# A sixteen-layer kernel: the first projections of the next stage executed at the end of the one before, another order of the 16-head units, and the norm's last steps on VectorE

**Profile.** The page is one execution under the profiler, slowest core; times in us unless marked ns, Lnnn a source line. Parts: engine busy times, 40 slices in busy tenths (PEclk is TensorE's granted clock), DMA queues, the critical chain, the costliest instruction groups (busy, mean ns, idle before and its releaser), DMA issues. The chain is left out here.

```text
span 3187.5 us, 40136 instructions
## 1 busy us (share of the span) xinstructions
PE 2986.1 (94%) x15070; PEld 1793.0 (56%) x15070; DVE 1373.9 (43%) x3111; ACT 1113.0 (35%) x1988; POOL 588.8 (18%) x821
## 2 busy tenths in 40 slices
PE   7989999889999999999999999999999999989756
PEld 3443455644465555556666666656776778644413
DVE  6758424576144114212233333333333332277497
ACT  3635414446132113111433433323333332236432
POOL 2020012120002222222000000023333331120163
PEclk9999999999999999999999999999999999999989
DMA  3021000030102331322100000000000000120131
GB/s 84 27 58 50 25 23 26 7 72 6 48 11 76 88 101 44 89 84 81 42 11 10 14 12 22 1 31 12 15 16 11 16 32 12 37 62 22 59 125 60
DMA packets 70507, 129.25 MB, mean 41 GB/s; under 512 B 15918, under 2 KB 43920, under 8 KB 70048
## 3 DMA queue, kind: packets, MB, share of 16 engines
q1 hardware_dynamic: 68396, 125.12, 13.2%
q10 hardware_dynamic: 1920, 1.57, 0.4%
HBM read 99.55 MB, written 1.54 MB: 32 GB/s over the span
## 5 line engine op out<-in xcount | busy, mean ns | idle before, releaser
L186 POOL TENSOR_SCALAR shift<-mv 128x1 f32<-128x1 f32 (+1 forms) x98 | 21.8, 223 | 1465.9 <-DVE scale L171 1465.7
L2289 DVE TENSOR_TENSOR L1f_inner<-L1f_ps_up,L1f_gate 128x512 f32<-128x512 f32 x96 | 66.4, 691 | 362.3 <-PE L1f_ps_up L2188 362.2
L1537 ACT ACTIVATE L2b_tanh<-L2b_ps_scores,L2b_inverse 128x512 f32<-128x512 f32 x192 | 110.6, 579 | 303.4 <-PE L2b_ps_scores L1495 303.4
L2270 ACT ACTIVATE L1f_gate<-L1f_ps_gate 128x512 f32<-128x512 f32 x96 | 57.4, 597 | 399.7 <-PE L1f_ps_gate L2169 399.7
L1134 ACT ACTIVATE L0f_weights<-L0f_ps_scores 128x1024 f32<-128x1024 f32 (+1 forms) x192 | 149.8, 812 | 111.1 <-PE L0f_ps_scores L966 84.1
L2152 POOL TENSOR_TENSOR L1f_inner<-L1f_inner,L1f_weight 128x512 f32<-128x512 f32 x96 | 119.2, 1266 | 365.8 <-DMA L1f_weight<-combine 350.6
L1504 PEld LDWEIGHTS L2b_ps_out<-L2b_v,L2b_weights 128*128 128x128 f32 x1152 | 141.3, 193 | 33.7 <-issue 28.4
L1942 ACT ACTIVATE L2a_probs<-L2a_ps_scores,L2a_negmax 128x512 f32<-128x512 f32 (+7 forms) x128 | 95.1, 743 | 172.3 <-DVE L2a_negmax L1976 172.3
L1495 PE MATMUL L2b_ps_scores<-L2b_q,L2b_k 128*128 128x512 f32 (+3 forms) x384 | 147.4, 487 | 1.0 <-DVE L2b_q L1597 0.8
L1504 PE MATMUL L2b_ps_out<-L2b_v,L2b_weights 128*128 128x129 f32 x1152 | 143.7, 277 | 2.9 <-POOL L2b_weights L1413 2.8
L1839 PE MATMUL L2a_ps_scores<-L2a_k,L2a_q 128*128 128x512 f32 (+3 forms) x384 | 145.2, 487 | 0.0
(11 more groups left out here) (639 smaller groups left out, 6274.1 us busy)
## 6 DMA issues: line engine op xcount, KB each, us to landing
L1f_w<-in_L1f_w SPq DMA_DIRECT2D x32, 384.0 KB, 3.8
L1f_weight<-combine SPq DMA_DIRECT2D x32, 384.0 KB, 4.5
L1f_weight<-combine SPq DMA_DIRECT2D x32, 256.0 KB, 4.7
scan_spread_b<-bc SPq DMA_DIRECT2D x16, 512.0 KB, 4.5
scan_spread_c<-bc SPq DMA_DIRECT2D x16, 512.0 KB, 3.9
L0f_qs<-L0f_part SPq DMA_DIRECT2D x96, 64.0 KB, 2.6
experts_early<-in_L1f_w SPq DMA_DIRECT2D x16, 384.0 KB, 3.6
L2a_early<-in_L2a_w SPq DMA_DIRECT2D x16, 384.0 KB, 3.1
```

What stands on the lines that cost most here:

```text
L1537: nc.scalar.activation(tanhs[u % 3][:, at:], ps_scores[u % 3][:, at:], ACT.Tanh, scale=inverse[e][:, NT + kt:NT + kt + 1]).then_inc(capped, 1)
```

**Old kernel.**

| | before |
|---|---|
| time, median of 3 | 3194.51 us (3187.84 to 3197.19) |
| profiled execution, its own time / span | 3189.21 us / 3187.5 us |
| PE busy | 2986.1 us (94%) |
| PEld busy | 1793.0 us (56%) |
| DVE busy | 1373.9 us (43%) |
| ACT busy | 1113.0 us (35%) |
| POOL busy | 588.8 us (18%) |
| mean granted clock of TensorE | 0.983 |

**Task.**

```python
x = x + _L0_attn_a_ref(_layernorm(x, axis=-1), ...)   # 16 heads of 16
x = x + _L0_ffn_ref(_layernorm(x, axis=-1), ...)      # 16 heads of 16, then a gated part
x = x + _L0_attn_b_ref(_layernorm(x, axis=-1), ...)   # normalises its input a second time
x = x + _L0_ffn_ref(_layernorm(x, axis=-1), ...)
x = x + _L1_attn_a_ref(_layernorm(x, axis=-1), ...)   # linear attention
x = x + _L1_ffn_ref(_layernorm(x, axis=-1), ...)      # 32 experts
x = x + _L1_attn_b_ref(_layernorm(x, axis=-1), ...)   # scan
x = x + _L1_ffn_ref(_layernorm(x, axis=-1), ...)
x = x + _L2_attn_a_ref(_layernorm(x, axis=-1), ...)   # 16 heads of 128
x = x + _L2_ffn_ref(_layernorm(x, axis=-1), ...)      # gated, ternary weights
x = x + _L2_attn_b_ref(_layernorm(x, axis=-1), ...)   # 16 heads of 128, capped scores
x = x + _L2_ffn_ref(_layernorm(x, axis=-1), ...)
x = x + _L3_attn_a_ref(_layernorm(x, axis=-1), ...)   # 16 heads of 16
x = x + _L3_ffn_ref(_layernorm(x, axis=-1), ...)      # low-rank experts
x = x + _L3_attn_b_ref(_layernorm(x, axis=-1), ...)   # state space scan
x = x + _L3_ffn_ref(_layernorm(x, axis=-1), ...)
```

**Change tried.** PSUM becomes one tensor of eight banks, and a stage hands a pair of banks over to the next one. At 17 ends of stages PE executes the next stage's first two projections of the half of the tokens that is ready (`begin`), where matmuls of zeros stood, and the next stage skips them. The 16-head stages order their units anew. For the one boundary with the doubled norm POOL keeps two powers, and DVE does the rest in three instructions (`find_shift`).

```diff
+    def begin(self, pe, n, bank, half=0):
+        if self.first is None:
+            return False
+        if self.loads:
+            pe.wait_ge(self.coming, 16 * len(self.loads))
+        if not self.first(n, bank, half):
+            return False
+        self.begun.add((n, half))
+        return True
...
         pool.tensor_tensor(scale, scale, root, ALU.pow).then_inc(done, 1)
         pool.tensor_tensor(shift, variance, root, ALU.pow).then_inc(done, 1)
-        pool.wait_ge(done, n + 1)
-        pool.tensor_scalar(scale, scale, 1e-8, None, ALU.mult).then_inc(done, 1)
-        pool.wait_ge(done, n + 3)
-        pool.tensor_tensor(scale, scale, shift, ALU.add).then_inc(done, 1)
-        pool.wait_ge(done, n + 4)
-        pool.tensor_tensor(scale, scale, inverse, ALU.pow).then_inc(done, 1)
-        pool.wait_ge(done, n + 5)
-        pool.tensor_tensor(shift, mean, scale, ALU.mult).then_inc(self.turned_mean, 1)
-        pool.wait_ge(self.turned_mean, g + 1)
-        pool.tensor_scalar(shift, shift, -1.0, None, ALU.mult).then_inc(self.shifted, 1)
+
+    def find_shift(self, dve, g):
...
+        dve.wait_ge(self.scaled, 2 * (g + 1))
+        dve.scalar_tensor_tensor(scale, scale, 1e-8, shift, ALU.mult, ALU.add).then_inc(self.inverted, 1)
+        dve.wait_ge(self.inverted, 2 * g + 1)
+        dve.reciprocal(scale, scale).then_inc(self.inverted, 1)
+        dve.wait_ge(self.inverted, 2 * g + 2)
+        dve.scalar_tensor_tensor(shift, core.mv[:, part, 0], -1.0, scale, ALU.mult, ALU.mult).then_inc(self.shifted, 1)
...
-QUAD_UNITS = [(0, 0), (0, 1), (1, 1), (2, 1), (3, 1), (1, 0), (2, 0), (3, 0)]
+QUAD_UNITS = [(0, 0), (1, 0), (0, 1), (1, 1), (2, 1), (3, 1), (2, 0), (3, 0)]
...
-            pe.wait_ge(following.x_added, 5)
-            for g in range(NT - 3, NT):
-                keep_busy(core, ps_out[0][:], 8 if following.kind == "norm" else 4)
-                turn_next(g)
-            keep_busy(core, ps_out[0][:], 5)
+            following.kept(pe, 3)
+            for n in range(2):
+                pe.wait_ge(following.x_added, 5 + n)
+                if not following.begin(pe, n, ps_out[n]):
+                    keep_busy(core, ps_out[n], 4)
+                turn_next(NT - 3 + n)
+            pe.wait_ge(following.x_added, 7)
+            keep_busy(core, ps_out[2], 4)
+            turn_next(NT - 1)
+            keep_busy(core, ps_out[2], 5)
...
+def first_of_gated(core, source, w, low_rank=False):
+    def first(n, bank, half):
+        for c in range(DC):
+            core.nc.tensor.matmul(bank, w[:, n * D + c * P:n * D + (c + 1) * P], source[:, c, 0:HALF],
+                                  start=(c == 0), stop=(c == DC - 1 and not (low_rank and n == 0)))
+        return True
+    return first
```

More of the change, by code:

```diff
@@ L30, in __init__ @@
         self.count = 0
-        self.next = None
+        self.next = self.entered = None
+        self.lead = 0
+        self.psum = whole.enter_context(nc.psum_tensor("psum", [P, 8, HALF], F32))
         def sb(name, shape, dt=F32):
@@ L60, in __init__, with pair, hand_over @@
         self.sems = []
+        self.lead = core.lead
+        self.pairs = [b for b in range(0, 8, 2) if b != self.lead]
+    def pair(self):
+        return self.pairs.pop(0)
+    def hand_over(self, b):
+        self.core.lead = b
     def sem(self, name):
@@ L181, in find_scale @@
         size = part.stop - part.start
-        inverse_root, root, inverse = (core.powers[:, n * NT:n * NT + size] for n in range(3))
-        n = (5 if self.kind == "norm" else 2) * g
+        inverse_root, root = (core.powers[:, n * NT:n * NT + size] for n in range(2))
+        n = 2 * g
         if self.kind != "norm":
@@ L286, in load_input @@
         rows = st.sb("rows", [3 * HEADS, TOK], BF16)
-        bank = [st.psum(f"turned{q}", [P, HALF]) for q in range(4)]
+        pairs = [st.pair(), st.pair()]
+        bank = [core.bank(pairs[q // 2] + q % 2) for q in range(4)]
         following = core.next.open(st, groups=PAIRS, kept_by_dve=(0, 2))
@@ L399, in paired_attention @@
         outT = st.sb("outT", [P, GROUPS, TOK])
-        ps_scores = [st.psum(f"scores{j}", [P, TOK]) for j in range(2)]
-        ps_turn = [st.psum(f"turn{n}", [P, HALF]) for n in range(2)]
-        ps_out, ps_y = st.psum("out", [P, HALF]), st.psum("y", [P, HALF])
+        halves, turn_pair, out_pair = (st.lead, st.pair()), st.pair(), st.pair()
+        ps_scores = [core.banks(b) for b in halves]
+        ps_turn = [core.bank(turn_pair + n) for n in range(2)]
+        ps_out, ps_y = core.bank(out_pair), core.bank(out_pair + 1)
+        begun = core.entered.begun
+        st.hand_over(turn_pair)
         projected, q_kept, k_kept, v_kept = st.sem("projected"), st.sem("q_kept"), st.sem("k_kept"), st.sem("v_kept")
@@ L435, in _, with project_qk @@
         def _(pe):
[L436 to L445, removed]
+            def project_qk(g, which, half, to):
+                for c in range(DC):
+                    last = nc.tensor.matmul(to, w[:, g, c, which * P:(which + 1) * P],
+                                            hT[:, c, half * HALF:(half + 1) * HALF],
+                                            start=(c == 0), stop=(c == DC - 1))
+                return last
+            for half in range(2):
+                for which in range(2):
+                    if (which, half) in begun:
+                        pe.sem_inc(projected, 1)
+                    else:
+                        project_qk(0, which, half, core.bank(halves[half] + which)).then_inc(projected, 1)
             for n in range(2):
@@ L588, in _ @@
         def _(dve):
-            dve.wait_ge(projected, 2)
-            nc.vector.tensor_copy(kT[:, 0, :], ps_scores[1][:]).then_inc(k_kept, 1)
+            for half in range(2):
+                dve.wait_ge(projected, 2 * half + 2)
+                nc.vector.tensor_copy(kT[:, 0, half * HALF:(half + 1) * HALF], core.bank(halves[half] + 1)
+                                      ).then_inc(k_kept, 1)
             def find_max(i, j):
@@ L770, in narrow_attention @@
         inverse = [st.sb(f"inverse{n}", [P, 4, 4]) for n in range(2)]
-        ps_ring = [st.psum(f"ring{n}", [P, HALF]) for n in range(BANKS)]
-        ps_scores = [st.psum(f"scores{n}", [P, 2, HALF]) for n in range(2)]
-        ps_out = st.psum("out", [P, HALF])
+        begun = core.entered.begun
+        ring_pair, out_pair, other_scores = st.pair(), st.pair(), st.pair()
+        scores_pair = (other_scores, st.lead) if (0, 1) in begun else (st.lead, other_scores)
+        ps_scores = [core.psum[:, b:b + 2, :] for b in scores_pair]
+        ps_ring = [core.bank(b) for b in (ring_pair, ring_pair + 1, out_pair)]
+        ps_out = core.bank(out_pair + 1)
+        st.hand_over(ring_pair if factor is None else scores_pair[1])
+        projections = list(PROJECTIONS)
+        if (0, 1) in begun:
+            projections[0:EARLY] = [(0, 1), (0, 0), (1, 0), (1, 1)]
         projected, firsts, rests, seconds, thirds = (st.sem(n) for n in ("projected", "firsts", "rests", "seconds",
@@ L800, in projection_bank, with await_projection @@
         def projection_bank(r):
-            return ps_scores[r // 2 % 2][:, r % 2, :]
+            n, half = projections[r]
+            return ps_scores[half][:, n % 2, :]
+        def await_projection(engine, r):
+            if projections[r] not in begun:
+                engine.wait_ge(projected, sum(p not in begun for p in projections[0:r + 1]))
         def free_bank(g):
-            return (ps_out[:], ps_ring[0][:], ps_ring[1][:], ps_ring[2][:], ps_scores[0][:, 0, :])[g]
+            return (ps_out, ps_ring[2], ps_out, ps_ring[2], ps_scores[0][:, 0, :])[g]
         def low_rows(half):
@@ L819, in stack_part @@
             n = q // 2 * 2 + side
[L820 removed]
+            r = projections.index((n, half))
             if part == 0:
@@ L1178, in split @@
             def split(r):
-                n, half = PROJECTIONS[r]
+                n, half = projections[r]
                 dve.wait_ge(firsts, r + 1)
@@ L1352, in capped_attention @@
             pair = st.sb("pair", [P, 2, heads])
[L1353 to L1356, removed]
+            begun = core.entered.begun
+            pairs = [st.pair() for _ in range(3)]
+            ps_make = [core.bank(st.lead + n) for n in range(2)]
+            ps_scores = [core.bank(b) for b in (pairs[0], pairs[0] + 1, pairs[1])]
+            ps_out, ps_sums = [core.bank(pairs[2] + n) for n in range(2)], core.bank(pairs[1] + 1)
             w_in = [st.sem("w_in_even"), st.sem("w_in_odd")]
@@ L1468, in make @@
                     n = made_order.index(step)
+                    if h == 0 and (n, 0) in begun:
+                        pe.sem_inc(made, 1)
+                        return
                     pe.wait_ge(kept, h * NM + (n - 2 + 1 + TWO))
@@ L1631, in project_rows @@
         turned = [st.sb(f"turned{n}", [P, HALF]) for n in range(3)]
-        ps_turn = [st.psum(f"turn{n}", [P, HALF]) for n in range(3)]
```

(104 more changed lines are left out.)

296 lines of the change are left out of this document (188 added, 108 removed).

**Effect.** The edit saved 1.0% of the run time.

| | before | after |
|---|---|---|
| time, median | 3191.36 us (3177.09 to 3197.19) | 3161.23 us (3148.46 to 3161.97) |
| ratio to before | | 0.9899, 95% interval 0.988 to 0.9919 |
| profiled execution, its own time / span | 3189.21 / 3187.5 us | 3161.97 / 3160.2 us |
| mean granted clock | 0.983 | 0.984 |

A forecast was written before the change was run, and what follows sets the result against it. The prediction took PE, busy for 94% of the span, as the bound. Its terms, 24 + 5 + 8 = 37 us off 3194.5, gave 3158 us, with a range of 3138 to 3182 us.

The forecast's parts named there:

- The size per boundary: At a stage's end, four real projections replace zeros, so a next stage that PE bounds starts 1.79 us further on.
- the ends would not grow: At stage ends, five zeros took 1.24 us, more than two real matmuls, so the ends should not lengthen.
- The sum over boundaries: At 17 boundaries, 30 us at most; part lost where copies or a scan set the pace, so 24 us counted.
- The norm: Before the doubled norm's stage, two powers left on POOL let PE's own work set the pace: 5 us gained.
- The order: In the four 16-head stages, the second unit asks 11 pieces of maxima, not 27: 2 us each, 8 us together.
- the feared other way: In four 16-head stages, worse-placed waits for maxima and a lower clock lose 12 us each: near 3213 us; slower, chance 0.07.
- the forecast 37 us: Whole kernel: 24 us from boundaries, 5 from the norm and 8 from the unit order, off 3194.5 us.

**Why the prediction was right, and where its terms were off.**

**The main cause is the early projections.** The kernel fell from 3191.36 to 3161.23 us; with the early projections at the ends of 15 stages undone, and all else kept, it took 3175.19 us, so 14 us of the 30 went with them. With all early projections alone, the order of the units and the norm as before, it took 3164.05 us, 28.3 us less than the kernel before beside it (3192.34 us); these include the two early pairs between the 16-head part and the gated part of layer 0. The two numbers do not agree, because the kernels also differ in clock: outside the four 16-head stages the trace with the early projections alone has 58.0 us at half clock, that of the change 81.9 us. Where the clock is full in every trace the gain is plain: each of the two ternary stages is 1.6 us shorter with early projections, and not shorter without them (68.2 us). The prediction said 3158 us, and faster.

**The size per boundary came out by luck: two errors cancelled.** The prediction took four records of 128x512 (1.79 us) for a whole early pair, and held that the ends would not grow. In the trace four records are one projection; the pair takes 3.44 us. Where TensorE sets the pace the next stage is 3.1 us shorter, not 1.79. But each real projection takes 1.72 us where zeros took 0.8, and the turn of the next tile stands behind it: the turns at the end of the wide attention went from 1.54 and 0.97 us apart to 1.94 and 1.94 us, and the end grew by 1.1 us there and by 1.5 us in the ternary stages. The net, 1.6 us (the ternary stages went from 68.2 to 66.6 us), is close to the forecast one. The zeros were not on the path; the projections in their place partly are.

**The sum over boundaries was too high.** The prediction counted 24 us over 17 of them. Fifteen gave 14 us, by the times with and without them; the trace without them has 10 us less at half clock, so a few us more at an equal clock. Where a stage begins with projections tile by tile, only one of the two was taken early, worth 1.79 us: the first low-rank stage gained that and lost 1.6 us at its end to the next stage's projections. The end of the capped attention grew by 0.6 us. The two pairs inside layer 0 were not run alone; with the boundary projections undone the second gated stage is still 3.43 us shorter than before, so the two pairs are worth 7 us at most.

**The norm gave 2 to 4 us, not 5.** The forecast was that with two powers left GpSimd no longer bounds the end of that stage, and TensorE's own work does. GpSimd's pace went from 2.85 to 2.30 us per tile, and it now waits 1.24 us of that for VectorE. But VectorE, which took over the last steps, copies the turned tiles late in its order, and TensorE waits 3.35 us there for the fourth tile and runs at half the clock after that wait. With the new norm and zeros in place of the early projection the wait is 3.58 us, with the old norm and the early projection 0.86 us: it came with the norm. With the early projections the gated stage ahead took 104.3 us with the old norm and 102.2 us with the new one; without those at the boundaries it fell from 107.7 to 100.5 us, of which the pair inside layer 0 explains 3.4 us and the norm at most the rest, 3.8 us.

**The order gave about the 8 us forecast, but not by the mechanism forecast.** With the old order the first 16-head stage takes 178.1 and 178.6 us up to its last addition, with the new 172.4 to 174.4 us; the last such stage gains about 4 us as well, the two between under 1 us. The forecast was that TensorE would wait less for row maxima, since the second unit asks 11 pieces of them and not 27; the feared other way was longer waits and a lower clock. The waits for maxima did not become fewer. PE's waits in the first 16-head stage by what released them (us in total, times, longest us), before and then after:

```profile
PE L0a_ps_ring L933 <- DMA L0a_ks<-L0a_part: 4.5, 2, 3.0
...
PE L0a_ps_ring L933 <- DVE L0a_piece_max L1216: 3.9, 15, 0.6
```

```profile
PE psum L994 <- DVE L0a_piece_max L1286: 5.6, 19, 0.9
...
PE psum L994 <- DMA L0a_ks<-L0a_part: 1.9, 1, 1.9
```

The wait for maxima on the score matmuls rose from 3.9 to 5.6 us. What fell is the first wait for the keys' transfer, from 4.5 to 1.9 us (5.6 us with the early projections and the old order), and the time at half clock, from 13.6 us (10.2 with the early projections and the old order) to 3.4 to 6.8 us in that stage.

**What was missing from the sum is the clock, in the linear attention above all.** Its second and third stage are 10.1 us longer in the profile after, at a granted clock of 0.62 and 0.93; 1.5 us of that are the early projections at the third stage's end, and the clock is the other 8.6 us. With matmuls of zeros among the thin matmuls of the second stage its clock is 1.00, and the change takes 3147.26 us; the kernel before with the same zeros takes 3184.66 us. In the profiles those zeros take 6.4 us off the two stages in the change and add 2.3 us in the kernel before, 8.6 us between them, about the shortfall of 7 us against the forecast 37 us. The distance of the two kernels is then 37.4 us. That it meets the forecast so well is partly luck: the 95% interval of the measured gain, 26 to 38 us, holds it too, and the boundaries and the norm gave less than forecast, while stages outside the linear attention won time by a clock that the sum did not hold (71.7 us at half clock in the change, 99.0 us before).

The early projections at the boundaries do not cause the low clock: without them that stage stood at 0.61, and with the wait in the stage ahead of it filled at 0.76. The fall itself belongs to the stage: in all six traces without zeros there, the kernel before included, the clock falls 5.3 to 6.6 us into it. What differs is how long it stays low: 3.4 us in the one profile before, 10.2 to 19.3 us in the five traces of the change and its variants (18.7 us in the change itself). Why it stays so much longer was not settled. A possible reading is that the change only moved the stage in time. The Trainium skill, "TensorE: Matmul & The Clock Gate", section "What's actually happening", says that the window in which the chip judges activity runs freely and does not start with the kernel, so that the same work meets it elsewhere. The traces agree in so far as executions of the very same kernel lie between 3148.46 and 3161.97 us, at mean clocks of 0.989 and 0.984. Since all five traces show the long fall, and there is only one trace of the kernel before, this reading is a guess.

**What to carry to other kernels.**

Replacing filler on an engine by real work is free only as far as the filler was off the path: compare the durations of the two, and look for what stands behind them in that engine's order. Count a projection by its time in the trace from start to next start, not by the number of records. When zeros hold the clock in one stage, look at every stretch that has thin matmuls or waits, since a gain of many small shifts can be given back there; and when a filler helps, check in the trace that it helped where it stands.

**What the runs showed of the hardware that had not been expected.**

In the linear attention's second stage TensorE was busy nearly all the time (22.24 of 24.31 us) and yet ran at half clock, 1.2 GHz, for 18.7 us. Its matmuls there use 16 or 64 rows (the number before the star below); where the clock falls, four of them take 1.1 us and no longer 0.65:

```profile
904.42 1.15 PE L3235 MATMUL psum<-la_anchored_q,la_anchored_k 16*64 16x64 f32 x32
906.64 0.65 PE L3222 MATMUL psum<-h,chunks_scores 64*64 64x256 f32 x4 [1.07 <-DVE chunks_scores L3264]
...
908.59 1.12 PE L3225 MATMUL psum<-chunks_states,la_decayed_q 16*64 16x256 f32 x4
```

Before the clock fell the engine had waited 1.07 us for VectorE's masked scores. The same wait stands in the kernel before, where the clock fell at the same place and was back after 3.4 us. About 20 matmuls of zeros over all rows brought the granted clock of that stage to 1.00, and cost less than the low clock did: 20.12 us against 24.31 us. In the kernel before, where the stage took 17.85 us at a clock of 0.90, the same zeros cost 2.3 us.

A mean granted clock of 0.984 or 0.989 for the whole run, which looks like nothing, goes with a difference of 12 us here between executions of one kernel (3161 and 3149 us). Two of the three terms of the prediction's sum (5 and 8 us) are smaller than that, and were read from single stages instead.
